# Graph network, first attention layer: the next chunk's edge logits placed between this chunk's sums, and the scan tables placed in the backward relation phase

## The chip, the core and the metric

One NeuronCore of a Trainium2 chip runs the whole program. The metric is the device time of one execution in microseconds. The engines are PE (TensorE; PEld is its weight load), DVE (VectorE), ACT (ScalarE), POOL (GpSimd, here mostly gathers by indirect DMA) and SP (SyncE, which issues the other DMAs). Each engine works through its own list in order and waits on semaphores.

## The reference, cut to what matters

Four graph layers over 3125 nodes with 256 features and 53125 edges sorted by destination: a relation layer (16 edge types, forward and backward), then four attention convolutions (kinds edge, elu, self, plain). The first attention layer (kind edge, 8 heads of 32) is the one that is changed:

```
h = (x @ W.T).reshape(n, 8, 32)
alpha = sum(h[src]*a_src) + sum(h[dst]*a_dst)
enc = relu(edge_attr @ edge_W.T + edge_b).reshape(E, 8, 32)
alpha = alpha + sum(enc * h[dst], axis=-1)          # the edge logits
alpha = leaky(alpha); ex = exp(alpha - segment_max(alpha, dst)[dst])
out = segment_sum(h[src] * ex / denom[dst], dst) + bias
x = layernorm(x + out)
```

## The kernel before, in words

Nodes lie in 25 windows of 128; `nt` holds the projected rows of all nodes in SBUF. Edges lie in 440 tiles of 128, each tile within one window of destinations. A turn is 4 tiles (STEP), a chunk is 10 turns (40 tiles), and a layer has 11 chunks. A layer is one call of `attention_edges`; between the layers stand `finish` phases (normalisation, next projection), and every phase ends in a barrier of all engines.

In `attention_edges` a chunk does three things:

- **Scans** (lines 1809 to 1898): from the attention terms to the logits `z`, then segmented maxima by scans on DVE with small transposes on PE (banks `scan_ps`, `small_ps`, `weight_ps`), then exponentials on ACT (lines 1758, 1760) into `weight_ps` and `rows`. It is one chain that goes from DVE to PE and back.
- **Sums** (lines 1901 to 1930 on DVE, 1705 to 1719 on PE): per tile DVE weighs the gathered source rows (`weigh`, line 1913), PE sums them per destination with a one-hot matrix (line 1718, two fp32 passes of 264 columns into `sum_ps[j]`, j = 0 to 3), and DVE adds the result to the accumulator of the window (line 1928). `weigh` of the tile four ahead follows each add. Every second turn DVE and PE load eight window registers (`windows.load`).
- **Terms**: small bf16 matmuls (`tile_terms`, line 1613, 24 columns) pick each edge's destination term with the transposed one-hot `hot_t`. In the other three layers those of the next chunk stand in the sums, one ahead of each sum matmul, in the last 240 columns of `sum_ps`, and `first_terms` makes those of chunk 0. In the first layer they stand in the edge logits.

Only the first layer has the **edge logits**, as a stretch of their own ahead of the scans: `destination_rows` on PE (lines 1637 to 1659), `convert` and `encode` on ACT (lines 1728 to 1738), `edge_logits` on DVE (lines 1788 to 1799). Per turn: ACT widens `hot_t` to fp32 `hot_f` (line 1732); PE makes 4 terms, 4 destination rows (line 1648, two fp32 passes of 256 columns each, by `nt` at a window register) and 4 encodings of the edge attributes (line 1657, bf16); ACT takes the encodings through Relu, two tiles at a time (line 1738); DVE multiplies two tiles of rows with two of encodings (line 1794, reading PSUM), twice, and reduces 1024 columns to 32 (line 1797). The rows lie in two sets of two banks by turns (`sum_ps[0]`, `sum_ps[1]` and `spare_ps`, `weight_ps`), the encodings in `sum_ps[2]` and `sum_ps[3]`, the terms in `scan_ps` and `small_ps`. Because these are the banks of sums and scans too, PE waits with a chunk's logits until all sums of the chunk before are taken:

```
if with_attr:
    pe.wait_ge(sum_taken, k * CHUNK + STEP)
    destination_rows(k)
```

SP feeds the logits by `destinations_used`: after a turn's terms the `hot_t` five turns ahead (RING), after its encodings the attributes two turns ahead (3 DMAs), and in the sums the one-hots five turns ahead. POOL gathers the rows of chunk k into half k % 2 (`take_rows`, line 709), behind the sums of chunk k - 2.

`scan_tables` (lines 622 to 698) is a phase of its own between `finish` of the relation layer and the first attention layer: three loads of the edge keys, comparisons on DVE, a store of `breaks`, 7 small matmuls on PE, 21 small copies on DVE. It needs nothing but the keys, which exist since the first phase. The backward relation phase (`relation_edges` with `project` false) starts with set-up work on DVE and PE (lines 985 to 1002 and 890 to 899) and then runs a loop over 110 turns: POOL gathers (line 884), PE sums (line 934), DVE adds (line 1049).

Of the kernel before, what the change touches and what calls it, by code (L numbers as in the profile page):

```python
# [621 lines left out]
def scan_tables(nc, tag, cst, dram, g):  # L622

    with ExitStack() as ctx:
        def sb(name, shape, dt=F32):
            return ctx.enter_context(nc.sbuf_tensor(f"{tag}_{name}", shape, dt))

        sem = phase_semaphores(nc, tag, ctx)

        key = sb("key", [SEG_ROWS, 3, SCAN_LEN])  # L630
        brk = sb("brk", [SEG_ROWS, 2, SCAN_LEN])
        brk_h = sb("brk_h", [SEG_ROWS, 2, SCAN_LEN], BF16)
        last = sb("last", [SEG_ROWS, SCAN_LEN])
        col = sb("col", [SEG_ROWS, 3])
        rows_ps = ctx.enter_context(nc.psum_tensor(f"{tag}_rows_ps", [P, 512], F32))
        last_ps = ctx.enter_context(nc.psum_tensor(f"{tag}_last_ps", [P, 512], F32))
        keys_in = sem("keys_in")
        vec = sem("vec")
        made = sem("made")
        turned = sem("turned")  # L640
        breaks_out = sem("breaks_out")
        block = ctx.enter_context(nc.Block())

        @block.sync
        def _(sp):
            line = dram["keys"].rearrange("t e -> (t e)")
            for i, by in enumerate((0, -1, 1)):
                sp.dma_start(key[:, i, :], line[P + by:P + by + TILES * P].rearrange("(r e) -> r e", r=SEG_ROWS))\
                    .then_inc(keys_in, 16)
            sp.wait_ge(made, 1)  # L650
            sp.wait_ge(made, 2)
            for way in range(2):
                sp.dma_start(dram["breaks"][way], brk_h[:, way, :]).then_inc(breaks_out, 16)
            sp.wait_ge(breaks_out, 32)

        @block.tensor
        def _(pe):
            pe.wait_ge(made, 2)
            ident = cst[0:SEG_ROWS, C_IDENT:C_IDENT + SEG_ROWS]
            for i in range(3):  # L660
                pe.matmul(rows_ps[0:1, i * P:i * P + SEG_ROWS], col[:, i:i + 1], ident, start=True, stop=True)
            for b in range(SCAN_TILES):
                mm = pe.transpose(last_ps[:, b * P:b * P + SEG_ROWS], last[:, b * P:(b + 1) * P], ident)
            mm.then_inc(turned, 1)

        @block.vector
        def _(v):
            s = Steps(vec)
            s.done(v.memset(g["chain_f"][:, :, :, :], -BIG))
            s.done(v.memset(g["chain_b"][:, :, :, :], -BIG))  # L670
            v.wait_ge(keys_in, 48)
            for i in range(2):
                s.done(v.tensor_tensor(brk[:, i, :], key[:, 0, :], key[:, 1 + i, :], ALU.is_equal))
            s.settled(v)

            s.done(v.tensor_scalar(brk[:, :, :], brk[:, :, :], -1.0, BIG, ALU.add, ALU.mult))
            s.settled(v)

            s.done(v.tensor_copy(brk_h[:, 0, :], brk[:, 0, :]))
            v.tensor_copy(brk_h[:, 1, ::-1], brk[:, 1, :]).then_inc(made, 1)  # L680
            s.done(v.tensor_scalar(last[:, :], brk[:, 1, :], -1.0, None, ALU.is_lt))
            s.done(v.tensor_reduce(col[:, 0:2], brk[:, :, :], AX.X, ALU.min))
            s.done(v.tensor_scalar(col[:, 2:3], brk[:, 0, 0:1], -1.0, None, ALU.is_ge))
            s.settled(v)
            v.wait_ge(made, 1)
            v.sem_inc(made, 1)
            v.wait_ge(turned, 1)
            for h in range(8):
                row = [rows_ps[0:1, i * P:i * P + SEG_ROWS].rearrange("a (k c) -> a k c", c=SCAN_ROWS) for i in range(3)]
                s.done(v.tensor_copy(g["chain_f"][:, :, h, 1:], row[0]))  # L690
                s.done(v.tensor_copy(g["chain_b"][:, :, h, 1:], row[1][:, :, ::-1]))
            s.done(v.tensor_copy(g["goes_on"][:, :], row[2][:, :, 0]))
            for b in range(SCAN_TILES):
                s.done(v.tensor_copy(
                    g["last"][:, :].rearrange("p (k c b) -> p (k c) b", c=SCAN_ROWS, b=SCAN_TILES)[:, :, b],
                    last_ps[:, b * P:b * P + SEG_ROWS]))
            s.settled(v)


# [43 lines left out]
def relation_edges(nc, tag, cst, d, dram, g, way, acc, xt, other, following):  # L743


    with ExitStack() as ctx:  # L746
# [19 lines left out]
        else:  # L766
# [12 lines left out]
            xw = sb("xw", [P, GROUP, FEAT])  # L779
            count = sb("count", [P, WINDOWS])  # L780
            inverse = sb("inverse", [P, WINDOWS])
            att = sb("att", [P, 2, FEAT])
            prod = sb("prod", [P, 2, 2, FEAT])
# [37 lines left out]
        def _(sp):  # L821
# [9 lines left out]
            if not project:  # L831
                load_weights(sp, d, following, w_sb, att, w_in)

# [33 lines left out]
            if project:  # L867
                for st in range(STAGES):
                    sp.wait_ge(stored[st], 16 * (WINDOWS * UNITS // 2 // STAGES) + 1)
            else:  # L870
                for i in range(GROUP):
                    sp.wait_ge(x_in[i], 32 * GROUPS)
                for i in range(HOTS):
                    sp.wait_ge(hots_out[i], 32 * (TILES // STEP // HOTS) + 1)
# [14 lines left out]
        def _(pe):  # L889
            pe.sem_inc(sum_made, GROUP_TURNS * STEP)  # L890
            pe.wait_ge(cleared, 2)
            if not project:
# [6 lines left out]
                pe.wait_ge(w_centred, 2)  # L899

# [79 lines left out]
        def _(v):  # L980
            v.sem_inc(sum_taken, STEP)
# [10 lines left out]
            if not project:  # L992
# [9 lines left out]
                centre_columns(v, w_sb, loop_ps, w_summed, w_centred)  # L1002
            regs = [v.alloc_register(f"{tag}_v_window{j}") for j in range(STEP)]
# [385 lines left out]
def attention_edges(nc, tag, cst, kind, heads, d, dram, g, rows, acc, nt, rest, bias_name, following):  # L1389
# [7 lines left out]
    CHAIN = 25 + (3 if own_edge else 0) + (0 if with_attr else 1)  # L1397
    with ExitStack() as ctx:
# [36 lines left out]
        if with_attr:  # L1435
            HALF_TERMS = TURNS // 2 * STEP * 24
            row_ps = [[sum_ps[0], sum_ps[1]], [spare_ps, weight_ps]]
            enc_ps = [sum_ps[2], sum_ps[3]]
            term_ps = [scan_ps, small_ps]
# [65 lines left out]
        def _(sp):  # L1505
# [36 lines left out]
            else:  # L1542
                for t in range(TURNS):
                    sp.wait_ge(terms_done, t + 1)
                    load_turn(t + RING, t % RING)

            def destinations_used(k, t):
                turn = k * TURNS + t
                sp.wait_ge(terms_done, turn + 1)
                if not is_last(k) or t < TURNS - RING:  # L1550
                    load_turn(turn + RING, t % RING)
                sp.wait_ge(enc_done, turn * 2 + 2)
                if not is_last(k) or t < TURNS - 2:
                    load_attr(turn + 2, t % 2)

            def turn_summed(k, t):
                turn = k * TURNS + t
                sp.wait_ge(sum_made, turn * STEP + (STEP + AHEAD))
                if not is_last(k) or t < TURNS - RING:
                    load_hot(turn + RING, t % RING)  # L1560
                if not with_attr and not is_last(k) and (k < CHUNKS - 2 or t < TURNS - RING):
                    load_turn(turn + (TURNS + RING), t % RING)

            def chunk(k, half):
                if with_attr:
                    for t in range(TURNS):
# [501 lines left out]
```

## Time and profile before

| | us |
|---|---|
| median of 3 runs (4813.12 to 4814.65) | 4814.5 |
| the profiled execution, its own time | 4820.46 |
| its span | 4818.7 |
| first attention layer, as a stretch of the span (1785 to 2735) | 950 |
| fourth attention layer (4084 to 4780) | 696 |
| busy over the span: PE / DVE / POOL / ACT | 3294.4 / 3372.9 / 2650.4 / 857.5 |

A row of the timeline gives the start in the span, the duration, engine, line, operation, output <- input, how many were merged (xN), and in brackets how long the engine was idle before and who released it. Starts of one engine overlap a little with the end before. A row of a table by stretches gives per engine the busy time and the count, then the granted PE clock (1.00 is 2.4 GHz, 0.50 is 1.2 GHz), the DMA share and GB/s.

### The profile page before, as it was taken

Reading aid. Unit: us, or ns where it says so; the run is one execution under the profiler, and the core shown is the slowest. Engines: PE = TensorE matmul, PEld = TensorE weight load, DVE = VectorE, ACT = ScalarE, POOL = GpSimd, SP = SyncE. Lnnn points to the kernel's source line nnn. Section 1 sums busy time; section 2 is a strip of 40 time slices with the busy share of each in tenths; the row PEclk is TensorE's granted clock in tenths of the full one; section 3 lists DMA queues with packets and bytes.
Section 4 is the critical chain, followed back from the end, with each engine's and each line's share of the span. In section 5 each row is a group of like instructions: output and inputs, shape, how many; then the busy total and the mean of one; then the engine's idle time right before and its main releaser. Section 6 shows DMA issues by size and latency. Waiting matters only on the chain. (4 is left out here: it accounts for less than half of the span.)

```text
span 4818.7 us, 60913 instructions
## 1 busy us (share of the span) xinstructions
PE 3294.4 (68%) x12590; PEld 1945.4 (40%) x12590; DVE 3372.9 (70%) x8429; ACT 857.5 (18%) x1843; POOL 2650.4 (55%) x2683
## 2 busy tenths in 40 slices
PE   7999899997666647676767735655555655456664
PEld 2444455554444434444444423333333332233332
DVE  6588766666555547777787747877667777477777
ACT  2222100002666542122121300000100000300001
POOL 4000177776777727453533167775177774377772
PEclk9999999998888877787888867877777777677777
DMA  5322366666666655343534265665266664466664
GB/s 181 143 99 96 121 205 202 201 197 187 199 196 197 185 137 163 109 141 99 142 103 102 82 182 174 195 185 145 91 183 173 190 190 110 134 176 193 191 177 111
DMA packets 414647, 757.28 MB, mean 157 GB/s; under 512 B 81954, under 2 KB 232805, under 8 KB 414217
## 3 DMA queue, kind: packets, MB, share of 16 engines
q0 software_dynamic: 127872, 354.77, 28.1%
q1 hardware_dynamic: 271860, 346.53, 21.9%
q10 hardware_dynamic: 14610, 52.65, 2.7%
q8 instruction: 102, 1.67, 0.1%
q14 instruction: 203, 1.66, 0.1%
HBM read 576.61 MB, written 177.01 MB: 156 GB/s over the span
## 5 line engine op out<-in xcount | busy, mean ns | idle before, releaser
L709 POOL DMA_INDIRECT rows<-dram_nodes,src_idx x1760 | 1695.0, 963 | 1138.3 <-issue 501.8
L1718 PE MATMUL att_sum_ps<-rows,att_onehot 128*128 128x265 f32 (+1 forms) x3520 | 1172.7, 459 | 55.4 <-ACT rows L1760 31.6
L1928 DVE TENSOR_TENSOR acc<-acc,att_sum_ps 128x265 f32 (+1 forms) x1760 | 748.6, 425 | 169.9 <-PE att_sum_ps L1718 130.5
L884 POOL DMA_INDIRECT fwd_rows<-dram_rel_table_f,fwd_idx x440 | 433.3, 985 | 598.3 <-ACTq L746 464.6
L1913 DVE TENSOR_TENSOR rows<-rows,att_weight_ps 128x256 f32<-128x256 f32 x1760 | 718.8, 415 | 13.2 <-ACT att_weight_ps L1758 12.4
L1718 PEld LDWEIGHTS att_sum_ps<-rows,att_onehot 128*128 128x128 f32 x3520 | 600.1, 209 | 315.6 <-DVE rows L1913 119.5
L884 POOL DMA_INDIRECT bwd_rows<-dram_rel_table_b,bwd_idx x440 | 417.5, 949 | 148.7 <-issue 125.5
L934 PE MATMUL bwd_sum_ps<-bwd_rows,bwd_onehot 128*128 128x257 f32 x880 | 297.8, 495 | 189.2 <-DMA bwd_rows<-dram_rel_table_b,bwd_idx 161.7
L1613 PE MATMUL att_sum_ps<-att_nt_part,att_hot_t 128*128 x1320 | 238.5, 186 | 248.7 <-DVE rows L1913 122.9
L323 PE MATMUL group_out_ps<-group_w_f,rel_xt 128*128 128x512 f32 x800 | 373.3, 598 | 0.0
L907 PE MATMUL fwd_out_ps<-w_b,rel_xt 128*128 128x512 f32 x800 | 363.1, 597 | 14.4 <-DVE fwd_rows L989 14.4
L1049 DVE TENSOR_TENSOR sums_b<-sums_b,bwd_sum_ps 128x257 f32 x440 | 185.8, 422 | 244.7 <-PE bwd_sum_ps L934 219.0
L1613 PEld LDWEIGHTS att_sum_ps<-att_nt_part,att_hot_t 128*128 128x128 bf16 x1320 | 134.5, 102 | 493.7 <-issue 444.4
L934 PEld LDWEIGHTS bwd_sum_ps<-bwd_rows,bwd_onehot 128*128 128x128 f32 x880 | 204.5, 245 | 288.7 <-issue 179.7
L593 DVE TENSOR_SCALAR group_hot_tile<-group_iota_t,group_tile_f,group_field 125x440 f16<-125x440 f16 x850 | 295.0, 390 | 0.0
L1750 ACT COPY att_first_col<-att_weight_ps 128x1 f32<-128x1 f32 x44 | 7.0, 159 | 1592.6 <-PE att_weight_ps L1687 1592.6
L962 ACT ACTIVATE bwd_distance<-cst,dst_slot 128x128 bf16<-128x128 f32 x440 | 139.1, 389 | 590.4 <-ACTq L953 590.4
L1049 DVE TENSOR_TENSOR nt<-nt,fwd_sum_ps 128x257 f32 x440 | 186.0, 423 | 68.7 <-PE fwd_sum_ps L934 21.8
L934 PE MATMUL fwd_sum_ps<-fwd_rows,fwd_onehot 128*128 128x257 f32 x880 | 217.6, 391 | 24.0 <-DMA fwd_rows<-dram_rel_table_f,fwd_idx 18.7
L1018 DVE TENSOR_TENSOR rel_stage<-fwd_out_ps,fwd_bias 128x512 f32<-128x512 f32 x200 | 137.9, 691 | 122.8 <-PE fwd_out_ps L907 105.3
L907 PEld LDWEIGHTS fwd_out_ps<-w_b,rel_xt 128*128 128x128 f32 x800 | 153.4, 192 | 166.2 <-issue 160.4
L934 PEld LDWEIGHTS fwd_sum_ps<-fwd_rows,fwd_onehot 128*128 128x128 f32 x880 | 170.7, 195 | 96.3 <-issue 68.5
(288 smaller groups left out, 4117.5 us busy)
## 6 DMA issues: line engine op xcount, KB each, us to landing
att_onehot<-dram_hot SPq DMA_DIRECT2D x440, 256.0 KB
att_hot_t<-dram_hot_t SPq DMA_DIRECT2D x440, 128.0 KB
dram_rel_table_f<-rel_stage ACTq DMA_DIRECT2D x100, 512.0 KB, 2.6
dram_rel_table_b<-rel_stage SPq DMA_DIRECT2D x100, 512.0 KB
dram_hot<-bwd_hot SPq DMA_DIRECT2D x110, 256.0 KB
rows<-dram_nodes,src_idx POOLq DMA_INDIRECT x1760, 3.3
dram_hot_t<-bwd_hot_t SPq DMA_DIRECT2D x110, 128.0 KB
dram_nodes<-nt SPq DMA_DIRECT2D x20, 660.0 KB
```

The costliest lines, as they stand in the source:

```text
L323: mm = pe.matmul(out_ps[n % 2][:, :], xt[:, w % GROUP, k, :], w_f[:, k, 2 * q:2 * q + 2, :].rearrange("p r f -> p (r f)"), start=(k == 0), ...
L593: mm = v.tensor_scalar(hot_tile[:, n, i, :], iota_t[0:EP, :], tile_f[:, bass.ds(j, 1)], field[:, i, bass.ds(j, 1)], ALU.is_equal, ALU.mult)
L709: gp.indirect_dma_start(out=rows[:, k % 2, t * STEP + j, 0:width], out_offset=None, in_=table, in_offset=bass.IndirectOffsetOnAxis(ap=idx[ ...
L884: gp.indirect_dma_start(out=rows[:, at * STEP + j, 0:FEAT], out_offset=None, in_=table, in_offset=bass.IndirectOffsetOnAxis(ap=idx[:, tile ...
L907: mm = pe.matmul(out_ps[u % 4][:, :], xt[:, i, k, :], w_b[:, k, 2 * q:2 * q + 2, :].rearrange("p r f -> p (r f)"), start=(k == 0), stop=(k ...
L934: pe.matmul(sum_ps[j][:, 0:FEAT + 1], onehot[:, tt % 2, j, :], rows[:, tt * STEP + j, 0:FEAT + 1], start=True, stop=True).then_inc(sum_mad ...
L962: act.activation(distance[:, tt % 2, j, :], cst[:, C_IOTA:C_IOTA + P], ACT.Abs, scale=-1.0, bias=g["dst_slot"][:, bass.ds(turn * STEP + j, ...
L1049: v.tensor_tensor(a, a, sum_ps[j][:, 0:FEAT + 1], ALU.add).then_inc(sum_taken, 1)
L1613: return pe.matmul(to, hot_t[:, t % RING, j * P:(j + 1) * P], nt_part[:, bass.ds(window, 1), :, :].rearrange("p a n f -> p (a n f)"), star ...
L1718: pe.matmul(sum_ps[j][:, 0:width], onehot[:, t % RING, j, :], rows[:, half, t * STEP + j, 0:width], start=True, stop=True).then_inc(sum_ma ...
L1913: v.tensor_tensor(messages, messages, weights.unsqueeze(3).to_broadcast([P, WEIGH, heads, D]), ALU.mult)\
L1928: v.tensor_tensor(a, a, sum_ps[j][:, 0:width], ALU.add).then_inc(sum_taken, 1)
```

## The change

The phase `scan_tables` goes. Its DMAs, comparisons, matmuls and copies now stand in the set-up of the backward relation phase: DVE does them after `centre_columns` and ahead of its loop, PE does its 7 matmuls there and waits for the copies before it goes on, SP loads the keys ahead of the weights and stores `breaks` ahead of its loop.

In the first attention layer the edge logits of chunk 0 stand ahead of all chunks, and those of chunk k + 1 stand in the sums of chunk k. The terms go where the other layers have them. Rows now lie in `spare_ps` (first half of a turn) and `scan_ps` (second half), encodings of both halves in the one bank `small_ps`, none of which the sums use. PE makes half a turn's rows and encodings after the sums of tile 1 and of tile 3; DVE takes the second half of the turn before (with the reduction) after tile 1, and the first half of this turn after tile 3. The last chunk's sums carry none.

```diff
+            def destination_rows(turn, b, of):
+                pe.wait_ge(enc_used, turn * 2 + b + 1)
+                for j in (2 * b, 2 * b + 1):
+                    mm = pe.matmul(row_ps[b][:, j % 2 * FEAT:(j % 2 + 1) * FEAT], hot_f[:, turn % 2, j * P:(j + 1) * P],
+                                   nt[:, bass.ds(of[j], 1), 0:FEAT].rearrange("p a f -> p (a f)"),
+                                   start=True, stop=True)
+                mm.then_inc(dst_done, 1)
+                pe.wait_ge(attr_in[turn % 2], (turn // 2 + 1) * 48)
+                if turn or b:
+                    pe.wait_ge(enc_out, turn * 2 + b)
+                for j in (2 * b, 2 * b + 1):
+                    mm = pe.matmul(enc_ps[:, j % 2 * FEAT:(j % 2 + 1) * FEAT], attr[:, turn % 2, j * P:(j + 1) * P],
+                                   attr_w[:, :], start=True, stop=True)
+                mm.then_inc(enc_done, 1)
...
                     if terms_too:
                         of = turn_windows(t, (turn + TURNS) * STEP)
                         pe.wait_ge(turn_in[t % RING], (k * 2 + (t // RING + 3)) * 16)
+                        if with_attr:
+                            pe.wait_ge(hot_f_made, turn + TURNS + 1)
...
                         pe.matmul(sum_ps[j][:, 0:width], onehot[:, t % RING, j, :],
                                   rows[:, half, t * STEP + j, 0:width], start=True, stop=True).then_inc(sum_made, 1)
+                        if with_attr and terms_too and j % 2 == 1:
+                            destination_rows(turn + TURNS, j // 2, of)
...
+            def encode_chunk(k):
+                for t in range(TURNS):
+                    turn = k * TURNS + t
+                    if turn + 1 < CHUNKS * TURNS:
+                        convert(turn + 1)
+                    for b in range(2):
+                        encode(turn, b)
...
+                if with_attr and not is_last(k):
+                    encode_chunk(k + 1)
...
                         v.tensor_tensor(a, a, sum_ps[j][:, 0:width], ALU.add).then_inc(sum_taken, 1)
                         if t < TURNS - 1 and j % WEIGH == 0:
                             weigh((t + 1) * STEP + j)
+                        if with_attr and not is_last(k):
+                            turn = (k + 1) * TURNS + t
+                            if j == 1 and t:
+                                logit_products(turn - 1, 1)
+                                logit_sums(turn - 1)
+                            elif j == 3:
+                                logit_products(turn, 0)
+                if with_attr and not is_last(k):
+                    logit_products((k + 2) * TURNS - 1, 1)
+                    logit_sums((k + 2) * TURNS - 1)
...
             def turn_summed(k, t):
...
-                if not with_attr and not is_last(k) and (k < CHUNKS - 2 or t < TURNS - RING):
+                if not is_last(k) and (k < CHUNKS - 2 or t < TURNS - RING):
                     load_turn(turn + (TURNS + RING), t % RING)
+                if with_attr and not is_last(k):
+                    attributes_used(turn + TURNS)
...
-        scan_tables(nc, 'scan', cst, dram, g)
```

`logit_products(turn, b)` is the multiplication of one half, `logit_sums(turn)` the reduction of a turn, `attributes_used(turn)` waits for the turn's encodings and loads the attributes two turns on. In the scans four reductions of 240 columns of `sum_ps` take the place of two of 480 columns.

## Rows read from the trace of the kernel before

**Rows 1.** Busy time by stretches: the whole first attention layer, all engines.

```profile
1785.00:2735.00 950.00, 678.46 (x2864) 417.66 (x2864) 729.49 (x1522) 192.89 (x375) 431.23 (x445) 0.80 0.43 119
```

**Rows 2.** Timeline of DVE: where the scans of chunks 0, 5, 10 begin.

```profile
1854.17 0.28 DVE L1809 TENSOR_SCALAR att_first_hot<-cst,dst_slot 128x128 f32<-128x128 f32 x1
...
2263.93 0.28 DVE L1809 TENSOR_SCALAR att_first_hot<-cst,dst_slot 128x128 f32<-128x128 f32 x1
...
2684.87 0.28 DVE L1809 TENSOR_SCALAR att_first_hot<-cst,dst_slot 128x128 f32<-128x128 f32 x1
```

**Rows 3.** Timeline of DVE, chunk 5: first weighing, last add, next product.

```profile
2281.55 1.42 DVE L1913 TENSOR_TENSOR rows<-rows,att_weight_ps 128x256 f32<-128x256 f32 x4 [0.56 <-ACT att_weight_ps L1758]
...
2311.93 0.43 DVE L1928 TENSOR_TENSOR acc<-acc,att_sum_ps 128x264 f32 x1 [0.21 <-DVE acc L1928]
...
2317.91 1.29 DVE L1794 TENSOR_TENSOR att_prod<-att_sum_ps,att_encoded 128x512 f32<-128x512 f32 x2 [5.55 <-ACT att_encoded L1738]
```

**Rows 4.** Timeline of DVE, sums of chunk 5: adds eight tiles apart, one more.

```profile
2296.19 0.43 DVE L1928 TENSOR_TENSOR acc<-acc,att_sum_ps 128x264 f32 x1 [0.31 <-PE att_sum_ps L1718]
...
2301.95 0.43 DVE L1928 TENSOR_TENSOR acc<-acc,att_sum_ps 128x264 f32 x1 [0.31 <-PE att_sum_ps L1718]
...
2302.63 0.42 DVE L1928 TENSOR_TENSOR acc<-acc,att_sum_ps 128x264 f32 x1
```

**Rows 5.** Timeline of DVE, logits of chunk 4: one turn and the next.

```profile
2157.91 0.69 DVE L1794 TENSOR_TENSOR att_prod<-att_spare_ps,att_encoded 128x512 f32<-128x512 f32 x1
...
2158.52 0.68 DVE L1794 TENSOR_TENSOR att_prod<-att_weight_ps,att_encoded 128x512 f32<-128x512 f32 x1
...
2159.24 1.22 DVE L1797 TENSOR_REDUCE att_dst_part<-att_prod 128x32 f32<-128x1024 f32 x1
...
2160.49 1.29 DVE L1794 TENSOR_TENSOR att_prod<-att_sum_ps,att_encoded 128x512 f32<-128x512 f32 x2
```

**Rows 6.** Timeline of PE and ACT, same logits: rows, encodings, Relu, terms.

```profile
2157.45 1.97 PE L1648 MATMUL att_sum_ps<-nt,att_hot_f 128*128 x8
...
2159.36 0.61 PE L1657 MATMUL att_sum_ps<-att_attr_w,att_attr 36*128 36x256 bf16 x4
2159.79 1.08 ACT L1738 ACTIVATE att_encoded<-att_sum_ps 128x512 f32<-128x512 f32 x2 [0.97 <-PE att_sum_ps L1657]
...
2159.90 0.26 PE L1613 MATMUL att_scan_ps<-att_nt_part,att_hot_t 128*128 x4
```

**Rows 7.** Timeline of PE in the fourth layer's sums: terms, each followed by its sum.

```profile
4396.92 0.18 PE L1613 MATMUL att_sum_ps<-att_nt_part,att_hot_t 128*128 x1
...
4398.28 0.18 PE L1613 MATMUL att_sum_ps<-att_nt_part,att_hot_t 128*128 x1 [0.63 <-DVE rows L1913]
...
4399.96 0.18 PE L1613 MATMUL att_sum_ps<-att_nt_part,att_hot_t 128*128 x1
...
4400.89 0.18 PE L1613 MATMUL att_sum_ps<-att_nt_part,att_hot_t 128*128 x1 [0.20 <-DVE acc L1928]
```

**Rows 8.** Timeline of DVE and PE where that layer's sums begin.

```profile
4383.59 1.42 DVE L1913 TENSOR_TENSOR rows<-rows,att_weight_ps 128x256 f32<-128x256 f32 x4 [0.56 <-ACT att_weight_ps L1758]
...
4386.79 0.43 DVE L1928 TENSOR_TENSOR acc<-acc,att_sum_ps 128x264 f32 x1 [1.77 <-PE att_sum_ps L1718]
...
4387.99 0.43 DVE L1928 TENSOR_TENSOR acc<-acc,att_sum_ps 128x264 f32 x1 [0.44 <-PE att_sum_ps L1718]
```

**Rows 9.** Busy time by stretches: the first layer's scans, and its sums.

```profile
2181.00:2199.00 18.00, 4.53 (x20) 2.94 (x20) 12.47 (x28) 1.18 (x4) 0.00 (x0) 0.52 0.02 3
...
2289.00:2312.00 23.00, 20.63 (x63) 9.13 (x61) 21.43 (x64) 0.00 (x0) 17.52 (x19) 1.00 0.70 199
```

**Rows 10.** Timeline of SP: first DMA of the scan phase, first of the attention layer.

```profile
1768.61 1.12 SPq L648 DMA_DIRECT2D scan_key<-dram_keys  x3
...
1784.78 12.34 SPq L1521 DMA_DIRECT2D att_breaks<-dram_breaks  x32
```

**Rows 11.** The line of the relation gathers on POOL: count, durations, first and last start.

```profile
L884 POOL DMA_INDIRECT bwd_rows<-dram_rel_table_b,bwd_idx x440: 942/946/1162, 1155.5 to 1705.8; - x147
```

More of the change, by code:

```diff
@@ L619, in group_and_project @@
         return w_b
[L622 to L697, printed above, removed]
@@ L779, in relation_edges @@
             xw = sb("xw", [P, GROUP, FEAT])
+            key = sb("key", [SEG_ROWS, 3, SCAN_LEN])
+            brk = key[:, 1:3, :]
+            brk_h = sb("brk_h", [SEG_ROWS, 2, SCAN_LEN], BF16)
+            last = sb("last", [SEG_ROWS, SCAN_LEN])
+            col = sb("col", [SEG_ROWS, 3])
+            rows_ps, last_ps = spread_ps
+            keys_in = sem("keys_in")
+            breaks_made = sem("breaks_made")
+            ends_made = sem("ends_made")
+            ends_turned = sem("ends_turned")
+            ends_taken = sem("ends_taken")
+            breaks_out = sem("breaks_out")
+            vec = sem("vec")
             count = sb("count", [P, WINDOWS])
@@ L831, in _ @@
             if not project:
+                line = dram["keys"].rearrange("t e -> (t e)")
+                for i, by in enumerate((0, -1, 1)):
+                    sp.dma_start(key[:, i, :], line[P + by:P + by + TILES * P].rearrange("(r e) -> r e", r=SEG_ROWS))\
+                        .then_inc(keys_in, 16)
                 load_weights(sp, d, following, w_sb, att, w_in)
+                sp.wait_ge(breaks_made, 2)
+                for scan in range(2):
+                    sp.dma_start(dram["breaks"][scan], brk_h[:, scan, :]).then_inc(breaks_out, 16)
             def store(n, tt):
@@ L872, in _ @@
                     sp.wait_ge(x_in[i], 32 * GROUPS)
+                sp.wait_ge(breaks_out, 32)
                 for i in range(HOTS):
@@ L899, in _ @@
                 pe.wait_ge(w_centred, 2)
+                pe.wait_ge(ends_made, 3)
+                edge = cst[0:SEG_ROWS, C_IDENT:C_IDENT + SEG_ROWS]
+                for i in range(3):
+                    pe.matmul(rows_ps[0:1, i * P:i * P + SEG_ROWS], col[:, i:i + 1], edge, start=True, stop=True)
+                for b in range(SCAN_TILES):
+                    mm = pe.transpose(last_ps[:, b * P:b * P + SEG_ROWS], last[:, b * P:(b + 1) * P], edge)
+                mm.then_inc(ends_turned, 1)
+                pe.wait_ge(ends_taken, 17 + SCAN_TILES)
             def unit(n, u):
@@ L1396, in attention_edges @@
     width = ROW + 1 if own_edge else FEAT + heads
-    CHAIN = 25 + (3 if own_edge else 0) + (0 if with_attr else 1)
+    CHAIN = 26 + (3 if own_edge else 0) + (1 if with_attr else 0)
     with ExitStack() as ctx:
@@ L1541, in _, with attributes_used @@
                     sp.dma_start(attr_w[n * 4:(n + 1) * 4, :], attr_w_part[:, n // 3, :]).then_inc(weights_in, 16)
[L1542 to L1551, printed above, removed]
-                sp.wait_ge(enc_done, turn * 2 + 2)
-                if not is_last(k) or t < TURNS - 2:
-                    load_attr(turn + 2, t % 2)
+            def attributes_used(turn):
+                sp.wait_ge(enc_done, turn * 2 + 2)
+                if turn + 2 < CHUNKS * TURNS:
+                    load_attr(turn + 2, turn % 2)
+            for t in range(TURNS):
+                sp.wait_ge(terms_done, t + 1)
+                load_turn(t + RING, t % RING)
+                if with_attr:
+                    attributes_used(t)
             def turn_summed(k, t):
@@ L1799, in edge_logits @@
                     .then_inc(part_made, 1)
+            if with_attr:
+                for t in range(TURNS):
+                    for b in range(2):
+                        logit_products(t, b)
+                    logit_sums(t)
             def chunk(k, i, half):
@@ L1961, in build @@
         nt = sb("nt", [P, WINDOWS, NTC])
+        g["chain_f"] = sb("chain_f", [1, CHUNKS, 8, SCAN_ROWS + 1], BF16)
+        g["chain_b"] = sb("chain_b", [1, CHUNKS, 8, SCAN_ROWS + 1], BF16)
+        g["goes_on"] = sb("goes_on", [1, CHUNKS])
+        g["last"] = sb("last", [P, TILES])
         g["w_sb"] = sb("w_sb", [P, 2, NTC])
```

152 lines of the change are left out of this document (67 added, 85 removed).

## Prediction

> **What bounds the kernel now.** I read the layer as a whole first, then the starts of its chunks, then one chunk on DVE and PE. The first attention layer takes 950 us, DVE 729 and PE 678 of them [rows 1], so neither is full and both are near it. A chunk takes (2684.87 - 1854.17) / 10 = 83.07 us [rows 2]. In chunk 5 the scans take 2281.55 - 2263.93 = 17.6 us [rows 2, 3], the sums to the end of the last add about 30.8, and 5.55 us pass on DVE before the first product of the next logits [rows 3]; the rest, some 29 us, are the ten turns of logits. So the three stretches stand one behind the other. In the sums DVE does eight tiles in 5.76 us, 0.67 each and a stop of 0.31 to 0.42 where it loads window registers [rows 4]: a full DVE. In the logits it is full too, a turn taking 2.58 us: 0.61 and 0.72 for the products, 1.25 for the reduction [rows 5]. POOL is no bound: 440 gathers take 550 us in the backward phase [rows 11], 50 us a chunk, against 83.
>
> So the move can't save DVE's work. It saves what stands between full stretches: the 5.55 us, the first logit turns after it, and the starts. In exchange PE must do rows and encodings in the sums, where it now only keeps pace.
>
> **The scan phase.** Removed: from its first DMA to the attention layer's first DMA, 1784.78 - 1768.61 = **16.2 us** [rows 10], all on the path, since every phase ends in a barrier. The same work now stands in the backward phase's set-up: 3 loads and 2 stores on SP, 7 matmuls on PE, some 30 instructions on DVE. All of it is at most those 16.2 us again, and it delays the start of PE's and DVE's loop there. Behind it wait the loop's adds, ACT's one-hots and SP's stores; POOL doesn't wait until it has filled 22 turns (88 gathers, 110 us). That phase is set by POOL: 440 gathers from 1155.5 to 1705.8, 1.25 us each without a hole [rows 11]. A loop that starts 16 us later catches up, so I cost it at nothing; without that cover it costs up to 16.2.
>
> **One turn of the new sums, DVE.** Four adds and four weighings with half of a register stop: 5.76 / 2 = 2.88 [rows 4]. Two products and a reduction: 0.61 + 0.72 and 1.14 to 1.25 (the reduction needs 1.22, and the next instruction no longer waits for it) [rows 5]. Sum 5.35 to 5.46.
>
> **The same turn, PE.** Term and sum: 4398.28 to 4399.96 is three tiles, 0.56 each [rows 7], so 2.24. Destination rows 2159.36 - 2157.45 = 1.91, encodings 2159.90 - 2159.36 = 0.54 [rows 6]. At the head of a turn PE pauses for registers and waits: 4396.92 to 4398.28 is 1.36, 0.80 more than a tile, and 4399.96 to 4400.89 is 0.93, 0.37 more [rows 7]; 0.58 in the mean. Sum **5.27**.
>
> So both engines need nearly the same. What each waits for: PE's rows of a half wait for the product of that half one turn before, and behind them stand the sums of tiles 2 and 3 (or of the next turn). From the sum of tile 3 to the next first half PE has rows, encodings, pause and two sums to do, 1.23 + 0.58 + 1.12 = 2.9 us; DVE needs an add, a weighing and a product for it, 0.67 + 0.61 and two hand-overs. That fits. The products wait for Relu; ACT needs 0.54 per half [rows 6] and has about two us. DVE's adds after the reduction wait for sums that PE made before. Two engines in order, both full and handing over eight times a turn, won't run without any wait: I take **5.5 us** a turn. The lower end is 5.35. No row shows PE's four added waits between sums; from below they cost nothing, as in the logits now, where PE ends a turn in the 2.58 that DVE needs; from above each costs the smaller pause of 0.37, which makes 5.27 + 4 x 0.37 = 6.75. They are nearest to the logits' own waits, being the same ones, so I stay near the lower end.
>
> **The ends of a chunk.** The first add comes 4386.79 - 4383.59 = 3.2 us after the first weighing where terms stand ahead of the sums [rows 8] (2.0 now). PE comes out of the scans at half clock (granted 0.52, against 1.00 in the sums [rows 9]); a tile then takes 1.1 to 1.2 [rows 8]. So turn 0 runs: second sum 1.1, first half of the rows and encodings at half clock 2.45, two sums 1.2, second half 1.25, pause 0.4, a sum and its add 0.8; turn 1 begins 3.2 + 7.2 = 10.4 us after the first weighing. In the last turn DVE weighs nothing, then waits for the last encodings, about 4.5 us after the turn's first add, and does a product and the reduction: 6.4 us to the next scans. The reductions of the terms add 0.1 to the scans, 17.7.
>
> A chunk is then 17.7 + 10.4 + 8 x 5.5 + 6.4 = **78.5 us**, 4.6 less than now, ten times: 46 us. The last chunk carries no logits, before as after.
>
> **Logits of chunk 0** stay ahead of all chunks, but with one bank for the encodings and one set for the rows where there were two: rows of a half wait for the product of the turn before. The chain rows 0.96, encodings 0.27, Relu 0.6, product 0.7 with hand-overs is about 2.7 a turn against 2.58, up to 3.1 at first: 0 to 6 us more, I take 3. **SP**: `hot_t` comes behind the one-hots, five turns ahead (27 us in place of 13); the attributes' three DMAs behind the turn's encodings, two turns ahead; nothing else is queued behind these waits but loads for later turns. I cost them at nothing; the cover is the lead. ACT's conversions run a turn ahead.
>
> **Sum.** 46 + 16 - 3 = 59 us less. Against the profiled execution, 4820.46, that is 4761.5; the median of the runs stands 6 us lower, 4814.5, and from it the forecast is **4756 us**.
>
> **Rivals.**
> 1. *PE's added waits cost their pause (slower).* PE drains at each of the four new waits of a turn, before rows and before encodings. The new time of a chunk is 34.5 + 8 turns; with the 13 us of the other terms it breaks even at a turn of 6.24. At 6.75 a chunk takes 88.5, 54 us more in all, less 13: 4855. For it: the pauses of 0.37 and 0.80 in [rows 7]. Against it: today's logit turn has the same waits and no such holes [rows 6]. 8%.
> 2. *PE loses its clock (slower).* If the alternation of banks kept PE at the lower level through the sums, its turn would be 2 x 4.69 + 0.58 = 10 us, a chunk 114, and the program 5110. The sums have a hand-over per tile today and are granted 1.00 [rows 9], so 2%. The Trainium skill, "TensorE: Matmul & The Clock Gate", section "A second HAM failure mode: psum-queue depth-cycling", describes this: a kernel that cycled through PSUM banks paused so often between its groups of matmuls that the clock fell back and rose again. By it this change is bad; the row says otherwise.
> 3. *No change to speak of.* A turn of 6.1 to 6.4, from both engines waiting for each other: within 10 us of now. 7%.
> 4. *The scan work isn't hidden.* Then 16 of the 59 are lost: 4772. Speaks against it: [rows 11]. 5%, inside the forecast's sign.
> 5. *DVE alone is the bound.* A turn of 5.35 and no loss in turn 0: a chunk of 76, 71 + 16 less, 4728. 10%.
>
> The same skill page, section "Single matmul latency", gives an estimate for a drain: its (398 + N) / 2.4 against N / 2.4 ns is 166 ns for each isolated matmul. Four of these a turn would give 5.9 and a chunk of 81.7, a program about 4790; no row here shows it by itself.
>
> **How the numbers follow.** The forecast's case is a turn of 5.35 to 5.8. The low end has a turn of 5.35 with little lost at the start, a chunk of 76.5 and nothing lost in the set-up: 66 + 16, 4733. The high end has a turn of 6.0 and 5 us lost in chunk 0: chunk 82.5, 6 + 11, 4798. What this kernel's measurement tells from no change is about 0.2%, 10 us. Faster holds the forecast, rivals 4 and 5 and turns up to 6.1: 0.83. Same 0.07, slower 0.10.
>
> **What would show it.** Right: no scan phase; backward gathers still without a hole, from start to end in 550 us; scans 78 to 79 us apart in the first layer, ten adds at tile 0 some 5.5 us apart, PE near 95% busy there at clock 1.00, no stretch of logits but for chunk 0; the other layers unchanged. Wrong: turns over 6 us with PE's idle time at the rows or encodings (rival 1), a granted clock below 0.9 in the sums (rival 2), DVE waiting for Relu at the products, or a backward phase that ends later.

## The result, and the profile after

| | before | after |
|---|---|---|
| median of 4 runs, us | 4814.57 (4813.12 to 4820.48) | 4726.7 (4719.76 to 4730.77) |
| profiled execution: its time, its span | 4820.46, 4818.7 | 4727.59, 4725.8 |
| first layer, from its first DMA to the last chunk's scans | 1784.78 to 2684.87 | 1771.09 to 2597.84 |

The ratio is 0.9817, 95% interval 0.9803 to 0.9831: 88 us faster, where 59 were forecast. Of the 92.9 us between the two spans, 2684.87 - 2597.84 = 87.0 stand ahead of the last chunk's scans. The other 5.9 come after that, where the work is the same, and the difference of the medians, 88 us, hardly has them.

The timeline of DVE after, where the scans of chunks 0, 5, 10 begin (against [rows 2]):

```profile
1846.17 0.28 DVE L1784 TENSOR_SCALAR att_first_hot<-cst,dst_slot 128x128 f32<-128x128 f32 x1
...
2222.52 0.28 DVE L1784 TENSOR_SCALAR att_first_hot<-cst,dst_slot 128x128 f32<-128x128 f32 x1
...
2597.84 0.28 DVE L1784 TENSOR_SCALAR att_first_hot<-cst,dst_slot 128x128 f32<-128x128 f32 x1
```

A chunk takes (2597.84 - 1846.17) / 10 = 75.17 us, in the mean 7.90 less than before: 79.0 for ten. Logits of chunk 0 with what stands ahead of them take 1846.17 - 1771.09 = 75.1 where they took 1854.17 - 1784.78 = 69.4: 5.7 given back. The layer begins 13.7 earlier. 79.0 - 5.7 + 13.7 = 87.0.

The mean of before hides one long chunk. From the scans of chunk 8 to those of chunk 9 the kernel before takes 91.96 us, the other nine 82.08 in the mean (with the scan tables moved alone, below, it is 91.97 again); after, all ten take 74.9 to 75.6. Timeline of DVE before, and a row of PE in that chunk's logits:

```profile
2509.19 0.28 DVE L1809 TENSOR_SCALAR att_first_hot<-cst,dst_slot 128x128 f32<-128x128 f32 x1
...
2601.15 0.28 DVE L1809 TENSOR_SCALAR att_first_hot<-cst,dst_slot 128x128 f32<-128x128 f32 x1
```

```profile
2590.76 0.61 PE L1657 MATMUL att_sum_ps<-att_attr_w,att_attr 36*128 36x256 bf16 x4 [2.56 <-DMA att_attr<-dram_attrs]
```

Five turns of logits there take 3.6 to 5.2 us in place of 2.58, and PE waits in four of them for the loads of the edge attributes (0.17, 1.27, 1.68 and 2.56 us). After, PE has no such wait in the layer. So about 9.9 of the 79.0 us come from this one chunk; an ordinary one gained 6.9. The attributes are loaded two turns ahead, and a turn of the loop that uses them now takes 5.13 us in place of 2.58. That this longer lead is what ended the waits is argued, not tried.

Turn 6 of chunk 5's sums, one of those at whose head DVE loads registers, and the start of turn 7, timeline of DVE (against [rows 4, 5]):

```profile
2275.77 0.42 DVE L1899 TENSOR_TENSOR acc<-acc,att_sum_ps 128x264 f32 x1
...
2277.11 0.68 DVE L1764 TENSOR_TENSOR att_prod<-att_scan_ps,att_encoded 128x512 f32<-128x512 f32 x1
2277.82 1.22 DVE L1770 TENSOR_REDUCE att_dst_part<-att_prod 128x32 f32<-128x1024 f32 x1
2278.96 0.42 DVE L1899 TENSOR_TENSOR acc<-acc,att_sum_ps 128x264 f32 x1
2279.29 0.41 DVE L1884 TENSOR_TENSOR rows<-rows,att_weight_ps 128x256 f32<-128x256 f32 x1
...
2280.30 0.68 DVE L1764 TENSOR_TENSOR att_prod<-att_spare_ps,att_encoded 128x512 f32<-128x512 f32 x1
2280.90 0.42 DVE L1899 TENSOR_TENSOR acc<-acc,att_sum_ps 128x264 f32 x1
```

No row has an idle time: a turn of 2280.90 - 2275.77 = 5.13 us is four adds, four weighings (0.33 each), two products (0.60, 0.71) and a reduction (1.14), and nothing else. The register stop of [rows 4] is gone.

Chunk 6 from its scans to those of chunk 7, timeline of DVE: first weighing, adds that open turns 0, 1 and 9, last reduction, next scans.

```profile
2297.76 0.28 DVE L1784 TENSOR_SCALAR att_first_hot<-cst,dst_slot 128x128 f32<-128x128 f32 x1
...
2315.50 1.41 DVE L1884 TENSOR_TENSOR rows<-rows,att_weight_ps 128x256 f32<-128x256 f32 x4 [0.56 <-ACT att_weight_ps L1727]
...
2318.69 0.43 DVE L1899 TENSOR_TENSOR acc<-acc,att_sum_ps 128x264 f32 x1 [1.78 <-PE att_sum_ps L1686]
...
2324.98 0.43 DVE L1899 TENSOR_TENSOR acc<-acc,att_sum_ps 128x264 f32 x1 [0.38 <-PE att_sum_ps L1686]
...
2366.02 0.42 DVE L1899 TENSOR_TENSOR acc<-acc,att_sum_ps 128x264 f32 x1
...
2371.49 1.22 DVE L1770 TENSOR_REDUCE att_dst_part<-att_prod 128x32 f32<-128x1024 f32 x1
2372.62 0.28 DVE L1784 TENSOR_SCALAR att_first_hot<-cst,dst_slot 128x128 f32<-128x128 f32 x1
```

The scans take 17.74, the first weighing until turn 1 9.48, eight turns 41.04 (5.13 each), the tail 6.60: 74.86. Forecast were 17.7, 10.4, 44 and 6.4.

Busy time by stretches, same chunk: scans, first 5 us of the sums, next 5, next 40 (columns as in [rows 9]).

```profile
2298.00:2315.00 17.00, 4.52 (x20) 2.93 (x20) 11.98 (x28) 0.43 (x2) 0.94 (x1) 0.50 0.07 18
2316.00:2321.00 5.00, 3.62 (x10) 2.58 (x10) 2.44 (x7) 0.59 (x2) 0.00 (x0) 0.50 0.09 22
2321.00:2326.00 5.00, 5.00 (x26) 3.17 (x24) 3.05 (x9) 1.70 (x3) 2.13 (x3) 0.97 0.35 108
2326.00:2366.00 40.00, 39.50 (x190) 24.04 (x188) 39.72 (x86) 13.50 (x24) 29.76 (x32) 1.00 0.65 189
```

PE works little in the scans (4.52 of 17 us) and comes out of them at the lower level, 1.2 GHz (0.50); it is at 2.4 GHz some 4 us after its first sum (4 to 5 in the ten chunks) and stays there. In the 40 us DVE is busy 39.72 and PE 39.50: both look full, and the trace alone doesn't say which of them sets the turn.

The relation gathers on POOL, and SP's first DMA of the attention layer (against [rows 11] and [rows 10]):

```profile
L827 POOL DMA_INDIRECT bwd_rows<-dram_rel_table_b,bwd_idx x440: 940/946/1624, 1154.5 to 1707.0; - x147
```

```profile
1771.09 12.31 SPq L1500 DMA_DIRECT2D att_breaks<-dram_breaks  x32
```

The gathers still fill the phase (552.5 us, 550.3 before). The layer begins 13.7 us earlier, not 16.2.

### The profile page after: what moved, and what is told of

Its sections match the earlier page's. It is cut to its first block and busy times, and to the rows that moved or that the text cites. A ratio compares the mean times of both kernels' runs of the same rounds, so it can differ in the third digit from the quotient of the medians.

```text
span 4725.8 us, 61115 instructions
## 1 busy us (share of the span) xinstructions
PE 3248.6 (69%) x12590; PEld 1912.4 (40%) x12590; DVE 3361.2 (71%) x8451; ACT 868.7 (18%) x1843; POOL 2646.0 (56%) x2683
## 5 line engine op out<-in xcount | busy, mean ns | idle before, releaser
L1686 PEld LDWEIGHTS att_sum_ps<-rows,att_onehot 128*128 128x128 f32 x3520 | 585.3, 207 | 176.3 <-issue 54.9
L1589 PE MATMUL att_sum_ps<-att_nt_part,att_hot_t 128*128 x1760 | 314.9, 185 | 290.3 <-DVE rows L1884 163.0
L1589 PEld LDWEIGHTS att_sum_ps<-att_nt_part,att_hot_t 128*128 128x128 bf16 x1760 | 176.9, 101 | 586.4 <-issue 529.2
```

The costliest lines, as they stand in the source:

```text
L1589: return pe.matmul(to, hot_t[:, t % RING, j * P:(j + 1) * P], nt_part[:, bass.ds(window, 1), :, :].rearrange("p a n f -> p (a n f)"), star ...
L1686: pe.matmul(sum_ps[j][:, 0:width], onehot[:, t % RING, j, :], rows[:, half, t * STEP + j, 0:width], start=True, stop=True).then_inc(sum_ma ...
```

## The experiments

**The two parts alone.** First the move of the scan tables alone: the kernel after, with the attention layers of before.

```diff
-        scan_tables(nc, 'scan', cst, dram, g)
```

> The first layer as before, the scan tables in the backward phase. Theory (the work hides behind the gathers, and the phase ends 2.5 us later as in the trace of after): first attention layer begins 13.7 us earlier, 4801 us. The forecast's step: 16.2 us earlier, 4798. Rival (the work isn't hidden): 4814, and the gathers end some 16 us later. If the 2.5 us were chance, the start of the layer lies 16 us earlier here.

Measured: 4800.13 us (10 runs), 0.9979 of before (0.9965 to 0.9992), 4 to 17 us less. SP's first attention DMA starts 15.3 us earlier than before:

```profile
1769.51 12.47 SPq L1502 DMA_DIRECT2D att_breaks<-dram_breaks  x32
```

Then the logits alone: the kernel before with the attention layers of after.

> The logits between the sums as after, the scan tables as a phase of their own as before. Theory (the two parts add up): ten chunks of 75.2 in place of 83.1 give 79 us, the logits of chunk 0 take back 5.7, so 73 us less, 4741 us. Rival (the parts lean on each other, for instance the chunk gains because something is warmer or earlier after the move): less than 60 us gained, over 4755, and a chunk over 76.5.

Measured: 4744.52 us, 0.9861 (0.9837 to 0.9884), 56 to 78 us less. SP's first scan-table DMA, and DVE's scans of chunks 0 and 10:

```profile
1770.40 1.20 SPq L648 DMA_DIRECT2D scan_key<-dram_keys  x3
```

```profile
1860.01 0.28 DVE L1803 TENSOR_SCALAR att_first_hot<-cst,dst_slot 128x128 f32<-128x128 f32 x1
...
2612.09 0.28 DVE L1803 TENSOR_SCALAR att_first_hot<-cst,dst_slot 128x128 f32<-128x128 f32 x1
```

A chunk takes 75.2 us, as in after: the chunk's gain belongs to the logits alone, and the parts add up within their intervals. The phases ahead of the scan tables are those of before, and yet they end 1.8 us later (1770.40 against 1768.61). The backward gathers take 552.5 us here too, and 64.2 us pass from the start of the last one to the end of the phase, where after has 64.1 and before 62.8. So the 2.5 us that after seems to lose against 16.2 also vary without the moved work, and no loss by the move is shown.

**Which engine sets the turn.** Work is taken from DVE, then from PE.

```diff
+                some = 8 if turn >= TURNS else D
...
-                                prod[:, :, :].rearrange("p a (h d) -> p (a h) d", h=8), AX.X, ALU.add)\
+                                prod[:, :, :].rearrange("p a (h d) -> p (a h) d", h=8)[:, :, 0:some], AX.X, ALU.add)\
```

> In the sums the reduction takes 8 of 32 columns of each head (256 in place of 1024), so DVE needs about 0.85 us less a turn; the logits of chunks 1 to 10 are left incomplete. Theory (DVE alone sets the turn of 5.13, PE needs 4.9 by its rows in the trace): a turn of 4.9, where PE is the bound. The forecast's figure for PE (5.27 with pauses): the turn stays at 5.13 or more. Rival (PE has much room): a turn of 4.3.

Measured: 4699.66 us (one run), a chunk of 71.6 us. PE's timeline, terms at the first tile and at the third of a turn, and the first of the next:

```profile
2331.61 0.19 PE L1589 MATMUL att_sum_ps<-att_nt_part,att_hot_t 128*128 x1
...
2332.74 1.02 PE L1607 MATMUL att_spare_ps<-nt,att_hot_f 128*128 x4
2333.70 0.39 PE L1615 MATMUL att_small_ps<-att_attr_w,att_attr 36*128 36x256 bf16 x2
2334.02 0.19 PE L1589 MATMUL att_sum_ps<-att_nt_part,att_hot_t 128*128 x1
...
2336.42 0.19 PE L1589 MATMUL att_sum_ps<-att_nt_part,att_hot_t 128*128 x1
```

The turn is 2336.42 - 2331.61 = 4.81, two halves of 2.41 and 2.40: two tiles 1.13, rows 0.96, encodings 0.32. PE has no pause at a head of a turn and none at its four added waits. Now DVE waits for PE (0.37 at the head of most turns). So PE needs 4.81, not 5.27. In the changed kernel DVE sets the 5.13, and PE has 0.32 to spare.

```diff
-                for j in (2 * b, 2 * b + 1):
+                for j in ((2 * b, 2 * b + 1) if turn < TURNS else (2 * b,)):
                     mm = pe.matmul(row_ps[b][:, j % 2 * FEAT:(j % 2 + 1) * FEAT], hot_f[:, turn % 2, j * P:(j + 1) * P],
```

> In the sums PE makes one destination row of the two in each half, so it needs 0.95 us less a turn; the logits of chunks 1 to 10 take a stale row for the other. Theory (DVE alone sets the turn): the turn stays at 5.13; only turn 0, where DVE waits for PE at half clock, gets shorter, by about 1 to 1.5 us a chunk, 4712 to 4717 us in all. Rival (the engines wait for each other, as the forecast's 5.5 had it): the turn gets shorter by 0.1 to 0.4, below 5.05, 4690 or less.

Measured: 4745.91 us (one run), 19 more than after, and neither case. At full clock the turn stays at 5.13, as the theory has it; two adds of tile 2, a turn apart:

```profile
2355.10 0.42 DVE L1899 TENSOR_TENSOR acc<-acc,att_sum_ps 128x264 f32 x1
...
2360.22 0.42 DVE L1899 TENSOR_TENSOR acc<-acc,att_sum_ps 128x264 f32 x1
```

The stretches of chunk 6 (scans, 15 us of sums, 5, 30) show why it lost:

```profile
2311.00:2329.00 18.00, 4.53 (x20) 2.94 (x20) 12.71 (x29) 0.66 (x3) 1.35 (x2) 0.52 0.09 24
2329.00:2344.00 15.00, 12.88 (x36) 7.41 (x37) 8.76 (x21) 3.62 (x7) 3.77 (x4) 0.50 0.25 74
2344.00:2349.00 5.00, 5.00 (x23) 2.71 (x21) 3.94 (x11) 1.70 (x3) 3.25 (x4) 0.82 0.46 145
2349.00:2379.00 30.00, 24.57 (x117) 13.17 (x117) 29.83 (x66) 9.78 (x18) 22.37 (x25) 1.00 0.66 194
```

With less to do PE stayed at half clock some 15 us into these sums, where after leaves it at about 4; it did so for 11 to 23 us in seven of the ten chunks. Turn 2 began 16.2 to 18.2 us after the first weighing in those, 14.6 to 15.1 in after. In the three chunks where the clock rose within 5 us, turn 2 began at 13.4 to 14.1 and the chunk took 73.3 to 74.0: there less work did pay. Why the clock stays low isn't shown by these rows. They show that the start of the sums hangs on the clock more than on this much of PE's work.

**Where the register stop went.** Two places for the products.

```diff
-                            elif j == 3:
+                            elif j == 2:
                                 logit_products(turn, 0)
```

> The product of a turn's first half stands after tile 2 in place of tile 3, so that DVE's load of window registers comes right behind a weighing, as in the kernel before, and no longer behind a product. Theory (the stop of 0.31 every second turn is the register load, and in the changed kernel it hides behind the product's 0.6 us): the stop is back at every second turn's first add, 0.31 each, the turn 5.28 in the mean, a chunk 1.2 us longer, 4739 us. Rival (the stop was PE's, which is now ahead): no stop, turn 5.13, 4727.

Measured: 4726.89 us (one run), a chunk of 75.1, no stop: the rival, or a theory too narrow. In the last chunk of after, which carries no logits, the stop of 0.31 stands at every eighth tile as in [rows 4] (adds at 2624.44, 2630.20, 2635.96). These are the heads of turns 2, 4 and 6, where DVE loads registers; turn 8, where it loads none, has no stop. If a product among the last weighings and adds is enough to cover it, the next run, which takes it out of them, must bring the stop back:

```diff
                             if j == 1 and t:
                                 logit_products(turn - 1, 1)
                                 logit_sums(turn - 1)
-                            elif j == 3:
+                            if j == 1:
                                 logit_products(turn, 0)
```

> Both products of a turn and the reduction stand after tile 1, so that the last instructions ahead of DVE's register load are two adds and two weighings, as in the kernel before and in the last chunk. Theory (the load costs a stop of about 1.3 us less what DVE still has in hand, and a product among the last three instructions fills that up): the stop of 0.31 is back at the first add of turns 2, 4, 6 and 8, the eight later turns 5.28 in the mean, a chunk about 1.2 us longer, 4739 us. Rival (DVE's work in hand reaches back to the reduction, or the stop was PE's): no stop, turn 5.13, 4727.

Measured: 4767.18 us (one run), a chunk of 78.4. DVE's timeline, opening adds of turns 2 and 4, and the reduction and product between:

```profile
2277.42 0.43 DVE L1899 TENSOR_TENSOR acc<-acc,att_sum_ps 128x264 f32 x1 [0.32 <-issue]
...
2279.49 1.22 DVE L1770 TENSOR_REDUCE att_dst_part<-att_prod 128x32 f32<-128x1024 f32 x1
2280.74 0.69 DVE L1764 TENSOR_TENSOR att_prod<-att_spare_ps,att_encoded 128x512 f32<-128x512 f32 x1
...
2288.34 0.43 DVE L1899 TENSOR_TENSOR acc<-acc,att_sum_ps 128x264 f32 x1 [0.31 <-issue]
```

The stop is back at turns 2, 4 and 6, now named as issue, not as PE. That it isn't PE's can be read from the sums that the stopped adds take. Timeline of PE, first before (for the add at 2296.19 in [rows 4]), then in this run (for the add at 2288.34):

```profile
2293.97 0.68 PE L1718 MATMUL att_sum_ps<-rows,att_onehot 128*128 128x264 f32 x2
```

```profile
2286.43 0.69 PE L1686 MATMUL att_sum_ps<-rows,att_onehot 128*128 128x264 f32 x2
```

They ended at 2294.65 and 2287.12, 1.54 and 1.22 us before those adds began. The reduction costs 1.25 again, because the product behind it waits until it is done. A turn is (2288.34 - 2277.42) / 2 = 5.46, the upper end of what the forecast had for DVE. The whole run missed its forecast of 4739 by 28 us: besides the stops and the reduction, turn 1 began 9.7 to 10.1 us after the first weighing in six chunks and 11.9 to 12.5 in four. An estimate that fits all three places: each add waits until the add before it is done, so when DVE loads its registers, it has in hand only what stands behind the add of tile 2: 3 x 0.33 us, and the product where there is one. 1.0 + 0.31 makes the load about 1.3 us; with the product's 0.6 it is covered. That the load is what stops DVE is shown by where the stop stands and when it goes; that the wait of the adds is the limit was not tried by itself.

**Turn 0.** Two moves that take work or waiting from PE's start.

```diff
+                if terms_too:
+                    first_of = turn_windows(0, (k + 1) * CHUNK)
                 pe.wait_ge(weights_made, k * 2 + 2)
```

> PE loads the window registers of a chunk's second and third turn ahead of its wait for the weights, not behind it, in all four layers. Theory (PE starts the sums 1.2 us late because eight registers are loaded behind the wait): the first add comes 2.0 us after the first weighing in place of 3.2, in all 40 chunks that carry terms, 40 to 48 us less in all, about 4680. Rival (PE's start waits for the weighed rows or the second exponentials): 3.2 stays, 4727.

```diff
+                if with_attr and terms_too:
+                    pe.wait_ge(hot_f_made, (k + 1) * TURNS + 1)
+                    only_rows((k + 1) * TURNS, 0, windows.take()[0:STEP])
                 pe.wait_ge(z_ready, k + 2)
```

> PE makes the first half's destination rows of the next chunk's turn 0 ahead of the scans, where it has nothing to do, and not in turn 0 at half clock. Theory (turn 0 is PE's at half clock, and its rows take 1.9 us of it): turn 1 begins 7.6 us after the first weighing in place of 9.5, a chunk of 73.3, 19 us less in all, 4708. Rival (as with fewer rows in the sums, PE stays longer at half clock when it has less to do): turn 1 and 2 at half clock, a chunk of 75 to 78, no gain or a loss.

Measured: 4731.76 and 4729.21 us (one run each), nothing gained. The first move did what it says: the first add comes 2.11 us after the first weighing in place of 3.19. But turn 1 begins at 8.6 to 9.2, in three chunks at 11.0; with the second move it begins at 9.4 to 10.7 (9.5 to 10.0 in after). The sums' first 6 us and the next 3 of each, by stretches:

```profile
2237.00:2243.00 6.00, 5.11 (x14) 3.24 (x15) 2.94 (x8) 1.64 (x4) 0.00 (x0) 0.50 0.07 19
2243.00:2246.00 3.00, 3.00 (x16) 1.95 (x15) 2.03 (x5) 0.82 (x3) 1.33 (x2) 0.96 0.23 72
```

```profile
2247.00:2253.00 6.00, 4.41 (x13) 2.54 (x14) 2.78 (x9) 1.38 (x3) 0.00 (x0) 0.50 0.07 17
2253.00:2256.00 3.00, 3.00 (x13) 1.92 (x12) 1.98 (x5) 0.56 (x2) 1.62 (x2) 0.75 0.34 102
```

What was saved at half clock was given back by more time at half clock. In the other three layers the first move can't pay for another reason, which the DVE timeline of after shows in the third layer:

```profile
3728.60 0.45 DVE L1797 TENSOR_TENSOR att_z<-rows,att_terms 128x160 f32<-128x160 f32 x1 [2.87 <-DMA rows<-dram_nodes,src_idx]
```

Most of their chunks, of about 51 us, wait for the gathers in the scans, 40 gathers at 1.25 us each; a faster start ends in a longer wait there. Over the three layers these waits add up to 130 us in after and 151 with the first move.

**The clock itself.**

```diff
+            def keep_busy(to, n):
+                for _ in range(n):
+                    pe.matmul(to[:, 0:P], ident, ident, start=True, stop=True)
...
+                pe.wait_ge(sum_taken, k * CHUNK + STEP)
+                keep_busy(weight_ps, 16 if with_attr else 8)
```

Behind the six steps of the scans stand 4, 2, 7, 2, 4 and 8 more, into `sum_ps[0]`.

> PE makes 43 (first layer) or 35 (others) idle fp32 products of 128 columns per chunk in the pauses of the scans, into banks that nobody reads. Theory (the start of the sums costs time because PE comes out of the scans at half clock): granted clock near 1.00 when the sums begin, second sum 0.56 after the first, turn 1 about 6.5 us after the first weighing, first layer 25 to 30 us less, and 1.5 us less in each of the other 33 chunks, 4650 in all. Rival (the products stand in the way of the scans' small matmuls): scans longer than 17.7, the gain smaller or gone. Second rival (the clock stays at half all the same): chunk of 75.2 or longer.

Measured: 4705.92 us (one run). Scans, turn 0 and the next 40 us:

```profile
2213.00:2230.00 17.00, 12.20 (x81) 10.93 (x80) 12.46 (x29) 0.71 (x3) 1.18 (x2) 0.86 0.09 24
2230.00:2238.00 8.00, 7.68 (x39) 5.53 (x38) 5.13 (x14) 2.90 (x6) 1.66 (x2) 0.88 0.19 53
2238.00:2278.00 40.00, 39.15 (x187) 23.88 (x185) 39.49 (x86) 12.60 (x23) 29.39 (x32) 1.00 0.64 188
```

The clock rose as the theory had it: 0.86 in the scans of this chunk, full clock at the first sum in all ten. Turn 1 began 7.56 us after the first weighing, not 6.5, and ten chunks took 725.3 us in place of 751.7, 72.5 each. The scans became shorter (16.96 here, 17.1 in the mean), not longer; only chunk 0's took more, 18.6. The other layers gained nothing, for the reason above (their waits for gathers add up to 192 us); the 4650 was wrong there.

The last kernel has the idle products in the first layer alone, both moves of turn 0 as above, and a second bank for the encodings of chunk 0. Two places of the edit:

```diff
-                for _ in range(n):
+                for _ in range(n if with_attr else 0):
...
-                    mm = pe.matmul(enc_ps[:, j % 2 * FEAT:(j % 2 + 1) * FEAT], attr[:, turn % 2, j * P:(j + 1) * P],
+                    mm = pe.matmul((weight_ps if b and turn < TURNS else enc_ps)[:, j % 2 * FEAT:(j % 2 + 1) * FEAT], attr[:, turn % 2, j * P:(j + 1) * P],
```

> The idle products in the scans of the first layer alone, with PE's register load ahead of the wait for the weights (all layers), the rows of the next chunk's first half ahead of the scans, and a second bank for the encodings of chunk 0. Theory (at full clock the two moves that gave nothing at half clock are worth their time, 1.1 us and 0.95 us in turn 0): turn 1 begins about 5.5 to 6 us after the first weighing, a chunk of 70.3 to 71, the first layer 42 to 48 us shorter than after, 3 to 4 more from chunk 0: 4676 to 4684 us. Rival (turn 0 is DVE's own as soon as PE is at full clock): a chunk of 72.4 as with the idle products alone, 4697.

Measured: 4673.55 us (4668.99 to 4681.98, 4 runs), 0.9701 of before (0.9673 to 0.973), the fastest kernel here. A chunk takes 70.3 us. First weighing and the opening adds of turns 0 and 1, timeline of DVE, and turn 0 by stretches:

```profile
2220.03 1.41 DVE L1907 TENSOR_TENSOR rows<-rows,att_weight_ps 128x256 f32<-128x256 f32 x4 [0.56 <-ACT att_weight_ps L1750]
...
2221.60 0.43 DVE L1922 TENSOR_TENSOR acc<-acc,att_sum_ps 128x264 f32 x1 [0.16 <-PE att_sum_ps L1709]
...
2225.65 0.43 DVE L1922 TENSOR_TENSOR acc<-acc,att_sum_ps 128x264 f32 x1 [0.37 <-PE att_sum_ps L1709]
```

```profile
2220.00:2226.00 6.00, 5.44 (x30) 3.50 (x29) 5.22 (x15) 2.81 (x5) 1.76 (x2) 1.00 0.25 80
```

Turn 1 begins at 5.62 (6.0 to 6.4 in four other chunks), 1.94 sooner than with the idle products alone: at full clock the two moves give the 2 us that they did not give at half clock. The second bank gave little: from the layer's first DMA to the scans of chunk 0 it takes 1851.53 - 1777.88 = 73.7, 1.4 less than after. That first DMA at 1777.88, behind code that is the same as in after (1771.09), shows once more how far the earlier phases spread.

## Why the prediction was too small

The direction, the mechanism and most steps held; the range did not hold the time, since its low end, 4733, rested on a turn that was too long.

- **The turn** is the step that failed: 5.5 forecast, 5.13 measured, 8 x 0.37 x 10 = 30 us, as much as the whole error of 29. Its mechanism was right, three of its sizes were not. "Four adds and four weighings with half of a register stop: 5.76 / 2 = 2.88" carried a stop over from rows where only short instructions stand ahead of the load; it is 2.68 here, since a product covers the load, and the run with both products early brings the stop back. The reduction was taken between 1.14 and 1.25; it is 1.14, since an add follows. And the allowance for two engines waiting on each other was not needed, because they aren't equal: PE needs 4.81, not 5.27. "At the head of a turn PE pauses for registers and waits ... 0.58 in the mean" was read from the fourth layer [rows 7], where PE waits for DVE; with DVE eased these pauses are gone. The lower end of 5.35 was therefore no lower end.
- **Rival 1** (PE's four waits cost their pause) falls with the same run: terms, sums, rows and encodings of the forecast without pauses are 4.69, the turn is 4.81, so at most 0.03 a wait. The Trainium skill, "TensorE: Matmul & The Clock Gate", section "Single matmul latency", has about 166 ns beyond the columns for a single matmul at full clock; no run here shows that at these waits.
- **Rival 2** (PE loses its clock in the sums): granted 1.00 from the second turn on. The Trainium skill, "TensorE: Matmul & The Clock Gate", section "A second HAM failure mode: psum-queue depth-cycling", tells of PE idling between its groups of matmuls; here PE alternates between banks without that (busy 39.50 of 40 us), and the clock stays up. The low clock stands in the scans and in the first 4 to 5 us of the sums.
- **Rival 3** (turns of 6.1 to 6.4) did not come: no turn behind turn 0 took more than 5.5.
- **Rival 5** (DVE alone is the bound) is what happened. Its 4728 is near to the measured time by chance: its turn was 5.35 with no loss in turn 0, the real ones are 5.13 with a loss.
- **Ends of a chunk**: 10.4 forecast, 9.47 to 9.97 measured, some 7 us less over ten chunks; tail 6.4, measured 6.6, 2 us more over ten; scans 17.7, measured 17.75. The half clock in turn 0 was right.
- **The chunk of before**: 83.07 was a mean with the long chunk in it. The 4.6 us forecast as saved hold 1.0 that comes from that one chunk, a gain that the prediction did not name; it takes nothing from the error above, since the new chunk was added up from rows without it.
- **Chunk 0**: 3 forecast with 0 to 6, 5.7 measured. DVE waits for Relu in each turn, 3.0 to 3.8 us a turn behind the first two where 2.7 to 3.1 were worked out.
- **Scan phase**: 16.2 forecast, 13.7 in the profile, 4 to 17 by the run with the move alone. The work is hidden: the loop's first add comes 42.4 us after the first gather where it came after 23.6, and the gathers end when they did, within 2 us. The 2.5 us that are missing are no loss that can be told from the spread of that phase.

## What to carry to other kernels

Two engines that both show 99% busy need not both be the bound; take a little work from one, look at the other's turn, and only then add an allowance for waits. A stop that a row shows belongs to the instructions around it: before carrying it into a new order, ask what that order gives the engine to do meanwhile. Where a clock is low at the start of a stretch, work moved out of the start may buy nothing until the clock is dealt with.

## What was not expected of the hardware

- Less work on PE made the kernel slower: with one destination row in two left out, PE stayed at 1.2 GHz for 11 to 23 us of the sums in seven of ten chunks and a chunk took up to 80.3 us, where 75.2 were measured with all rows.
- Idle products of PE in the scans are cheap (43 a chunk, scans 17.1 us in the mean with them and 17.75 without) and are worth 2.6 us a chunk in the layer that isn't bound by its gathers.
- The profile names PE as releaser of the 0.31 us stop in [rows 4], though the sum that the add takes had ended 1.54 us before. In the run with the products early it names issue for the stop at the same heads of turns, where DVE loads its registers.
